# Placing the first layer's products one group later in a cross-network kernel

## The diff under test

All uses of the seven step places for tiles after the first come from these lists. Selections 1, 3 and 5 stand one place later; TensorE's high product of a step stands five places behind its selection in place of four, the low one eight in place of seven, and the last one seven in place of six. The split of x1 goes from place 34 to 35, the turn of x0 from 35 to 36. The places of the first tile's own selections (`FIRST_SELECT_AT`, `FIRST_X1_AT`) are not edited, and ScalarE's and VectorE's distances to the selection stay as they are.

```diff
-SELECT_AT = [0, 4, 9, 13, 18, 22, 27]
+SELECT_AT = [0, 5, 9, 14, 18, 23, 27]
 HIGH_AFTER, WHOLE_AFTER, LOW_AFTER = 1, 1, 3
-HIGH_PRODUCT_AFTER, LOW_PRODUCT_AFTER = 4, 7
-LAST_PRODUCT_AFTER = 6
+HIGH_PRODUCT_AFTER, LOW_PRODUCT_AFTER = 5, 8
+LAST_PRODUCT_AFTER = 7
 G_AT = 8
 DIAGONAL_AT = [2, 4, 7, 9, 11, 12, 13, 15]
-X1_AT = 34
-X0_AT = 35
+X1_AT = 35
+X0_AT = 36
```

## What the kernel has to compute

```python
def _cin_layer(X0, Xi, W, b):
    H = W.shape[0]
    F0_, Fi = (X0.shape[1], Xi.shape[1])
    Wr = W.reshape(H, F0_, Fi)
    return jnp.einsum('hjk,bjd,bkd->bhd', Wr, X0, Xi) + b[None, :, None]
X0 = embedded_features          # (512, 39, 16)
Xi = X0
for W, b in Ws:                 # three layers of 128
    Xi = _cin_layer(X0, Xi, W, b)
    res.append(Xi.sum(axis=2))
...
h = jnp.maximum(h @ W_top1 + b_top1, 0.0)
h = jnp.maximum(h @ W_top2 + b_top2, 0.0)
y = h @ W_top3
```

## The kernel as it stood

| what | us |
|---|---|
| median of 3 runs | 741.03 (740.58 to 741.94) |
| profiled execution, its own time | 740.34 |
| span in its profile | 738.5 |
| TensorE (PE) busy | 673.5 (91%) |
| VectorE (DVE) busy | 574.2 (78%) |
| ScalarE (ACT) busy | 501.7 (68%) |
| GpSimd (POOL) busy | 515.7 (70%) |

### Profiler output for the unedited kernel

One profiled execution on the slowest core, in us unless ns is written; L12 is line 12 of the kernel. 1 busy time (PEld: TensorE's weight loads), 2 busy tenths in 40 slices (PEclk: granted clock), 3 DMA queues, 4 the chain that ended last, 5 costly groups with the idle time before them and its releaser, 6 DMA issues.

```text
span 738.5 us, 11257 instructions
## 1 busy us (share of the span) xinstructions
PE 673.5 (91%) x3093; PEld 500.1 (68%) x3093; DVE 574.2 (78%) x1727; ACT 501.7 (68%) x1476; POOL 515.7 (70%) x485
## 2 busy tenths in 40 slices
PE   3756999989998999999999999999999999999998
PEld 2334776666676787667666787667776787776865
DVE  2627889988898858988898858988889858989830
ACT  2626677777777748777767747777778748787632
POOL 6776888878887748877887848877865535656630
PEclk9867999999999999999999999999999999999999
DMA  8220000000000000000000000000000200000000
GB/s 244 82 70 3 4 4 2 3 3 4 4 3 2 3 2 4 4 3 3 2 4 3 3 3 4 3 3 3 2 2 1 73 22 1 0 1 2 0 1 0
DMA packets 8776, 10.72 MB, mean 15 GB/s; under 512 B 3792, under 2 KB 7504, under 8 KB 8457
## 3 DMA queue, kind: packets, MB, share of 16 engines
q1 hardware_dynamic: 3593, 8.68, 3.5%
q0 software_dynamic: 5120, 1.32, 2.0%
HBM read 9.99 MB, written 0.00 MB: 14 GB/s over the span
## 4 chain that ended last, share of the span: by engine, by line
PE 46%; DVE 23%; POOL 11%; ACT 10%; issue 10%; DMA 0%; POOLq 0%; DVEq 0%; SPq 0%; ACTq 0%
DVE sum_d L613 14%; PE bank L724 10%; PE bank L726 9%; PE bank L725 9%; POOL feat L346 7%; ACT products L451 5%; PE bank L747 5%; PE bank L739 3%; DVE z_low L581 3%; POOL sum_a L355 3%; PE bank L692 2%; DVE z_high L586 2%; ACT G L389 2%; PE bank L706 2%; PE bank L699 2%
## 5 line engine op out<-in xcount | busy, mean ns | idle before, releaser
L613 DVE SCALAR_TENSOR_TENSOR sum_d<-bank,x0T,sum_d 128x128 f32<-128x128 f32 x1280 | 345.2, 338 | 18.9 <-PE bank L726 18.8
L451 ACT ACTIVATE products<-bank,x0T 128x128 f32<-128x128 f32 x768 | 219.6, 372 | 145.5 <-PE bank L726 145.1
L724 PE MATMUL bank<-w_high,x_high 128*128 128x512 f32 (+1 forms) x640 | 277.5, 434 | 15.4 <-DVE sum_d L613 11.9
L726 PE MATMUL bank<-w_high,x_low 128*128 128x512 f32 (+1 forms) x640 | 249.2, 389 | 0.0
L725 PE MATMUL bank<-w_low,x_high 128*128 128x512 f32 (+1 forms) x640 | 248.8, 389 | 0.0
L346 POOL DMA_INDIRECT feat<-in_tables,idx x160 | 169.5, 1060 | 34.8 <-issue 20.7
L355 POOL TENSOR_TENSOR sum_a<-products 128x512 f32<-128x512 f32 x64 | 87.8, 1372 | 122.3 <-ACT products L451 122.3
L724 PEld LDWEIGHTS bank<-w_high,x_high 128*128 128x128 f32 x640 | 121.8, 190 | 51.5 <-DVE sum_d L613 15.0
L725 PEld LDWEIGHTS bank<-w_low,x_high 128*128 128x128 f32 x640 | 121.7, 190 | 24.5
L726 PEld LDWEIGHTS bank<-w_high,x_low 128*128 128x128 f32 x640 | 121.2, 189 | 24.7
L613 DVE SCALAR_TENSOR_TENSOR sum_d<-bank,x0T,first_products 128x128 f32<-128x128 f32 x256 | 71.9, 341 | 55.4 <-ACT first_products L451 26.7
(11 more groups left out here) (67 smaller groups left out, 556.1 us busy)
## 6 DMA issues: line engine op xcount, KB each, us to landing
feat<-in_tables,idx POOLq DMA_INDIRECT x160, 2.4
G<-in_w SPq DMA_DIRECT2D x1, 2496.0 KB, 9.5
w_sb<-in_w SPq DMA_DIRECT2D x1, 2496.0 KB, 9.8
feat<-in_wt SPq DMA_DIRECT2D x1, 768.0 KB, 4.8
feat<-in_wt SPq DMA_DIRECT2D x1, 512.0 KB, 5.9
G<-in_w0a SPq DMA_DIRECT2D x1, 448.0 KB, 3.6
G<-in_w0b SPq DMA_DIRECT2D x1, 448.0 KB, 4.7
G<-in_selections SPq DMA_DIRECT2D x1, 438.3 KB, 5.4
```

The source lines that it names most:

```text
L451: last = nc.scalar.activation(dst[:, at + i * HID:at + (i + 1) * HID], src[:, i * HID:(i + 1) * HID], ACT.Copy, scale=x0_column(t, c, j))
L613: nc.vector.scalar_tensor_tensor(sum_d[:, n % 2, at], src[:, at], x0_column(t, c, j), so_far, ALU.mult, ALU.add).then_inc(d_done, 1)
L724: mm(dst, x1_high[:, t % 2, at], w1_high[:, cols], start=True, stop=False)
L726: mm(dst, x1_low[:, t % 2, at], w1_high[:, cols], start=False, stop=True).then_inc(p_full, 1)
```

## Forecast, written ahead of the run

No single engine fills the steady tile of about 41 us; TensorE, VectorE and ScalarE pass stops to each other over five PSUM banks. 741.0 - 20.4 + 14.6 = 735.2 us, predicted as 735 us, range 725 to 745.

## Measured

Run time went down by 1.6%.

The changed kernel takes 730.51 us (728.75 to 731.78, five runs) beside 741.94 us for the kernel before on the same chip: a ratio of 0.9842, 95% interval 0.9827 to 0.9857.

The account below looks back on a forecast made before the run.

Parts of the forecast that it names:

- 20.4 of the 24.0 us of stops are gained: TensorE's first-layer stops before selections and low products total 24.0 us; later selections and products win back 20.4 us.
- The reason given for the selections: Selections 3 and 5 get four places behind ScalarE's square, not three; those at 9, 18, 27 three, no G copy ahead.
- ScalarE's copy of x0T now comes behind its products of group 36 and holds TensorE, before the product for G at place 38, for 0.97 us: The product for G shares a bank with ScalarE's later copy of x0T and waits: a new stop of 0.97 us.
- 14.6 us in 15 tiles; I hide none: TensorE's new stop at place 38 costs 14.6 us in full, none hidden by VectorE's 4.22 us of queued work.
- VectorE's 13.6 us before x1's split is the same time seen from another engine: VectorE's wait before x1's split shrinks as it takes group 34 first; its 13.6 us add no separate gain.
- The other side: Selections' 12.2 us stays, only 11.8 us is gained, the new stop is paid whole: 743.8 us; chance of slower 0.30.

## Review

### Why the prediction was right in direction and short in size

The main cause of the measured 1.6% is TensorE's stops in the first layer. TensorE runs its list in order, and the first layer's steps stood in it a little ahead of what they needed: a selection before ScalarE had squared the last one out of the only bank for it (12.2 us of idle), a low product before VectorE had subtracted (7.1 us), the last low product likewise (4.7 us). With later selections and later products, and the split of x1 and the turn of x0 left as they were, the kernel took 723.92 us where the kernel before took 741.41 us: this pair alone gives 17.5 us, more than the 11.4 us of the whole change, which pays part of it back for the later turn of x0.

- "20.4 of the 24.0 us of stops are gained": nearly right, with some luck; 17.5 us were. The sum took 11.8 us before the low products whole and 8.6 of the 12.2 us before selections, a size that nothing was read for. Both kinds of stop went from TensorE's rows almost wholly. The reason given for the selections also held: the three whose lead over ScalarE's square was shortened (places 9, 18 and 27) did not merely begin to wait in place of the others. But a row is not a price: in the kernel with these two parts alone TensorE's rows lose 23.3 of the 24.0 us and gain 15.5 us elsewhere, 9.8 us before groups whose bank VectorE still holds and 5.7 us for GpSimd's x2T.
- Not seen: the two do not add. Later products alone gave 7.4 us and later selections alone 2.1 us, and together they gave 17.5 us. In the kernel with later selections alone the stop before low products rose from 7.1 to 9.7 us: with one stop gone TensorE came sooner to the other. That explains part of the shortfall; the rest is open.
- "ScalarE's copy of x0T now comes behind its products of group 36 and holds TensorE, before the product for G at place 38, for 0.97 us": the mechanism was right, down to the order in the timeline. The row shows 0.81 us of idle in one tile, 10.6 us in 13 tiles.
- The step that failed is the next: "14.6 us in 15 tiles; I hide none". With the turn of x0 put back alone the changed kernel went from 730.51 to 723.84 us, so the stop cost 6.7 us (5.5 us by the ratios to the kernel before). By windows of one tile, those in which TensorE was busy throughout paid 0.94 to 1.07 us, the others from nothing to 0.50 us. The forecast of 735.2 us with 6.7 in place of 14.6 us and 17.5 in place of 20.4 us is 741.0 - 17.5 + 6.7 = 730.2 us, beside 730.51 us measured. That these two terms fill the gap is no proof of its own: it says only that the third part, the later split of x1, gives nothing beside them.
- "VectorE's 13.6 us before x1's split is the same time seen from another engine": right. With the other parts in, the split at place 35 or at 34 makes no difference (723.84 and 723.92 us), and the wait shrank to 4.8 us when only the products moved. The split moved alone made the kernel slower, 745.61 beside 741.41 us: in four tiles TensorE then stood about 2.1 us for GpSimd's x2T and ran at a granted clock of 0.50 right after.
- The other side, in which only the low products' 11.8 us is gained and the stop paid whole (743.8 us), did not come: the stop before selections went, and of the new stop 5.5 to 6.7 us were paid, less than half of the 14.6.

The Trainium skill, "Perfetto Trace Analysis", section "Optimization Strategies", advises that when the matmul engine waits for others, one should speed up those that block the critical path. The traces agree that TensorE's waits were the place to look, but here no engine was made faster: VectorE's busy time stayed at 574.2 and 574.4 us, and the order alone gave the time.

### What to carry to other kernels

Where several engines run fixed lists in step, price a stop by what limits that stretch: a stop of the same 0.8 us cost about 1 us in tiles where TensorE had no idle time, and from nothing to 0.50 us in the others, so count stops by kind of tile and not times their number. Move a step and all that hangs on it together, since with one stop of a chain gone the next can hold the engine longer: the two parts gave 7.4 and 2.1 us apart and 17.5 us together. And look at what shares a buffer with a step before moving it: the turn of x0 moved one place behind a group of ScalarE's and took back 5.5 to 6.7 of 17.5 us, and it had no need to move.

### What the runs showed of the hardware that was not expected

VectorE's subtraction of the same 128x512 tile, both inputs in SBUF, took from 0.67 to 2.43 us in the kernel before and from 0.67 to 1.93 us after, while its products from a PSUM bank stay at 0.33 to 0.35 us each. The timeline after shows one such subtraction, on 32 partitions, beside an addition of GpSimd's:

```profile
334.50 1.27 POOL L355 TENSOR_TENSOR sum_a<-sum_a,products 128x512 f32<-128x512 f32 x1 [0.36 <-ACT products L451]
...
335.12 1.19 DVE L586 TENSOR_TENSOR z_high<-z,z_high 32x512 fp32r<-32x512 f32 x1
```

GpSimd's addition ends at 335.77, and VectorE's ends 0.54 us later; the shortest of this shape takes 0.68 us. It is the rule in this trace and not one case. Between 30 and 680 us, 65 of VectorE's subtractions for the first layer begin, by the rows, while an addition of GpSimd's runs, and 58 of them end 0.54 to 0.59 us after it, however much of it was left. The 34 that meet no addition take 0.67 to 0.69 us, but for one of 1.53 us. It goes the other way too: GpSimd's addition for x2T, whose median is 0.46 us, took 1.02 us at 606.44, where a subtraction of 0.68 us began 0.02 us behind it. The Trainium skill, "SBUF — State Buffer", section "SBUF: two separate sides", states that a VectorE operation with two SBUF inputs and a GpSimd operation that reads SBUF exclude each other on a shared port. The rows agree with that; no run here took GpSimd's work away to show it.
